# A graph layer's row gathers: one tile in eighteen chunks through ScalarE's DMA queue, four one-hot picks fewer

## The edit

Two edits. `picked_tiles` leaves the second pick out in chunks 24, 72, 120 and 168 as well, so tile 6 of these four is gathered by POOL. And a second row path is added, on ACT's queue: in nine chunks (38, 56, ... 182) tile 6 is fetched by 128 DMAs of one row each. ACT issues eight of them behind its ReLU in each of sixteen chunks, from 18 to 3 chunks ahead of the one that wants the tile, and copies the finished tile into `gathered` at the end of the chunk before.

```diff
-        return [TILES - 2, TILES - 1] if c % 3 == 0 and c % 48 else [TILES - 1]
+        return [TILES - 2, TILES - 1] if c % 3 == 0 and c % 24 else [TILES - 1]
...
+    SLOW_EVERY = 18
+    SLOW_AT_ONCE = 8
+    slow_chunks = list(range(2 * SLOW_EVERY + 2, NC, SLOW_EVERY))
+    slow_steps = {slow_chunks[t] - 1 - s: (t, P - s * SLOW_AT_ONCE - SLOW_AT_ONCE)
+                  for t in range(len(slow_chunks)) for s in range(2, 2 + P // SLOW_AT_ONCE)}
+    slow_steps = {c: (t, r0 + 2 * SLOW_AT_ONCE) for c, (t, r0) in slow_steps.items()}
...
-                if j not in picked_tiles(c) and not (c in row_chunks and j == ROWS_TILE)]
+                if j not in picked_tiles(c) and not (c in row_chunks + slow_chunks and j == ROWS_TILE)]
...
+            sp.dma_start(slow_sources[:, :],
+                         chunk_rows(src)[slow_chunks[0]:NC:SLOW_EVERY, ROWS_TILE * P:(ROWS_TILE + 1) * P]
+                         ).then_inc(s_slow_sources_loaded, 16)
             sp.dma_start(row_sources[:, :],
...
+            def load_slow(t, r0):
+
+                if t == 0 and r0 == 0:
+                    act.wait_ge(s_slow_sources_loaded, 16)
+                    act.wait_ge(s_Y_stored, 16 * stores)
+                if t >= 1 and r0 == 0:
+                    act.wait_ge(s_slow_copied, t)
+                _, ends = nc.values_load_multi_w_load_instructions(
+                    slow_sources[t:t + 1, r0:r0 + SLOW_AT_ONCE], engines=(mybir.EngineType.Activation,), min_val=0,
+                    max_val=N - 1, skip_runtime_bounds_check_because="the ends of edges are nodes")
+                for r, end in zip(range(r0, r0 + SLOW_AT_ONCE), ends):
+                    act.dma_start(slow_tile[r:r + 1, :], Y_rows[bass.ds(end, 1), :]).then_inc(s_slow_landed, 16)
+
+            def copy_slow(c):
+                t = slow_chunks.index(c)
+                act.wait_ge(s_slow_landed, 16 * P * (t + 1))
+                nc.scalar.copy(gathered[c % G][:, ROWS_TILE * D:(ROWS_TILE + 1) * D], slow_tile[:, :]
+                               ).then_inc(s_slow_copied, 1)
...
                 rectify(c)
                 if c + 1 in row_chunks:
                     copy_rows(c + 1)
+                if c + 1 in slow_chunks:
+                    copy_slow(c + 1)
+                if c in slow_steps:
+                    load_slow(*slow_steps[c])
...
                     if c in row_chunks:
                         dve.wait_ge(s_rows_copied, row_chunks.index(c) + 1)
+                    if c in slow_chunks:
+                        dve.wait_ge(s_slow_copied, slow_chunks.index(c) + 1)
```

More of the change, by code:

```diff
@@ L78, in gnn_residual_layernorm_kernel @@
     assert ROWS_EVERY * ROWS_AT_ONCE >= P and len(row_chunks) == len(range(2 * ROWS_EVERY + 1, NC, ROWS_EVERY))
+    SLOW_EVERY = 18
[4 more added lines that the diff above has]
+    slow_steps = {c: (t, r0 + 2 * SLOW_AT_ONCE) for c, (t, r0) in slow_steps.items()}
+    assert not any(c in row_chunks or ROWS_TILE in picked_tiles(c) for c in slow_chunks)
     def gathered_tiles(c):
@@ L138, in gnn_residual_layernorm_kernel @@
         row_sources = sb("row_sources", [len(row_chunks), P], i32)
+        slow_sources = sb("slow_sources", [len(slow_chunks), P], i32)
+        slow_tile = sb("slow_tile", [P, D])
         row_tile = [sb(f"row_tile{u}", [P, D]) for u in range(2)]
@@ L258, in gnn_residual_layernorm_kernel @@
         s_rows_copied = sem("s_rows_copied")
+        s_slow_sources_loaded = sem("s_slow_sources_loaded")
+        s_slow_landed = sem("s_slow_landed")
+        s_slow_copied = sem("s_slow_copied")
         s_edges_T = sem("s_edges_T")
```

## The program it belongs to

```python
features = H[id_Xe[0]]                               # one row of x for each edge
M_in = jnp.concatenate([features, Xe], axis=1)
Y = jax.nn.relu(M_in @ M_W.T + M_b)
Z = jax.ops.segment_sum(Y, id_Xe[1], num_segments=H.shape[0])
H_next = jax.nn.relu(jnp.concatenate([H, Z], axis=1) @ U_W.T + U_b)
x = _layernorm(x + H_next)
```

## Baseline

| | before |
|---|---|
| runs (median) | 1671.68 us |
| profiled execution, its own time | 1672.69 us |
| its span, first to last instruction | 1670.8 us |
| mean granted TensorE clock | 0.994 |
| busy: PE, DVE, POOL, ACT | 1630.3, 1327.9, 1242.5, 322.4 us |

### Profiler output for the unedited kernel

One profiled execution on the slowest core, in us unless ns is written; L12 is line 12 of the kernel. 1 busy time (PEld: TensorE's weight loads), 2 busy tenths in 40 slices (PEclk: granted clock), 3 DMA queues, 4 the chain that ended last, 5 costly groups with the idle time before them and its releaser, 6 DMA issues.

```text
span 1670.8 us, 48392 instructions
## 1 busy us (share of the span) xinstructions
PE 1630.3 (98%) x18304; PEld 1564.1 (94%) x18304; DVE 1327.9 (79%) x1364; ACT 322.4 (19%) x662; POOL 1242.5 (74%) x1323
## 2 busy tenths in 40 slices
PE   5899999999999999999999999999999999999995
PEld 5899999999999999999999999999999999999992
DVE  5787887887888888788788788788778878878873
ACT  4431111111111111111111111111111111111113
POOL 6777777777777777777777777777777777777773
PEclk9999999999999999999999999999999999999997
DMA  7222222222222222222222222222222222222221
GB/s 167 64 65 58 56 66 60 55 66 59 60 60 60 60 59 60 60 60 60 66 60 60 60 60 60 59 61 60 60 59 60 65 55 60 63 57 59 66 43 41
DMA packets 147453, 104.09 MB, mean 62 GB/s; under 512 B 100874, under 2 KB 125418, under 8 KB 147216
## 3 DMA queue, kind: packets, MB, share of 16 engines
q0 software_dynamic: 41568, 42.63, 13.2%
q1 hardware_dynamic: 104530, 56.69, 13.2%
q10 hardware_dynamic: 1118, 1.62, 0.4%
HBM read 97.62 MB, written 3.20 MB: 60 GB/s over the span
## 4 chain that ended last, share of the span: by engine, by line
PE 96%; DVE 1%; ACT 1%; issue 0%; DMA 0%; POOL 0%; DVEq 0%; SPq 0%; POOLq 0%; ACTq 0%
PE p_pick L949 60%; PE p_messages L956 13%; PE p_messages L918 11%; PE p_edges_T L900 7%; PE p_bc L936 3%; PE p_messages L1002 1%; DMA u_stage<-in_L_gnn_U_W_dram 0%; ACT block_start L482 0%; DVE XZ L684 0%; POOL Y L426 0%; PE p_messages L857 0%; PE p_edges_T L868 0%; DVE onehot_src L741 0%; PE p_pick L832 0%; ACT Y_parts L493 0%
## 5 line engine op out<-in xcount | busy, mean ns | idle before, releaser
L399 POOL DMA_INDIRECT gathered<-Y_rows,src_all x1256 | 1185.3, 944 | 383.0 <-issue 379.6
L949 PE MATMUL p_pick<-Y_parts,onehot_src 128*128 128x192 bf16 x12201 | 1037.8, 246 | 0.4 <-DVE onehot_src L741 0.4
L949 PEld LDWEIGHTS p_pick<-Y_parts,onehot_src 128*128 128x128 bf16 x12201 | 1012.6, 98 | 10.6 <-issue 0.7
L741 DVE TENSOR_TENSOR onehot_src<-p_dve,block_start 128x6272 bf16<-128x6272 int16 x249 | 847.1, 3421 | 6.5
L508 ACT COPY edges_T<-p_edges_T 128x512 f32<-128x512 f32 x196 | 114.5, 584 | 1174.3 <-PE p_edges_T L900 1174.3
L956 PE MATMUL p_messages<-onehot,messages 128*64 128x72 f32 x3126 | 237.5, 229 | 2.0 <-ACT messages L528 2.0
L956 PEld LDWEIGHTS p_messages<-onehot,messages 128*64 128x64 f32 x3126 | 208.5, 137 | 25.6 <-ACT messages L528 2.5
L918 PE MATMUL p_messages<-w_edges,edges_T 128*128 128x128 f32 x1564 | 213.0, 279 | 4.9 <-ACT edges_T L508 4.8
L918 PEld LDWEIGHTS p_messages<-w_edges,edges_T 128*128 128x128 f32 x1564 | 190.7, 192 | 6.2 <-ACT edges_T L508 3.4
L705 DVE TENSOR_REDUCE gathered<-p_pick 128x64 f32<-128x192 f32 x249 | 86.9, 349 | 92.6 <-PE p_pick L949 92.6
L696 DVE SCALAR_TENSOR_TENSOR onehot<-p_dve,base,dst_all 128x576 f32<-128x576 f32 x195 | 157.4, 807 | 0.0
(11 more groups left out here) (101 smaller groups left out, 203.0 us busy)
## 6 DMA issues: line engine op xcount, KB each, us to landing
edges<-in_edge_attr_dram SPq DMA_DIRECT2D x190, 192.0 KB
row_tile<-Y_rows SPq DMA_DIRECT2D x1920, 0.2 KB
gathered<-Y_rows,src_all POOLq DMA_INDIRECT x1256
edges<-in_edge_attr_dram SPq DMA_DIRECT2D x191, 64.0 KB
Y_rows<-Y SPq DMA_DIRECT2D x6, 256.0 KB
out_dram<-Y SPq DMA_DIRECT2D x6, 256.0 KB
edges<-in_edge_attr_dram SPq DMA_DIRECT2D x5, 256.0 KB
xb<-in_x_dram SPq DMA_DIRECT2D x1, 768.0 KB
```

What stands on the lines that cost most here:

```text
L399: nc.gpsimd.indirect_dma_start(out=gathered[c % G][0:parts, j * D:(j + 1) * D], out_offset=None, in_=table, in_offset=bass.IndirectOffsetO ...
L741: nc.vector.tensor_tensor(onehot_src[k % SLOTS][:, :, :], sources.unsqueeze(1).to_broadcast([P, NW, P]), block_start[:, :, :], ALU.is_equa ...
L949: last = nc.tensor.matmul(p_pick[k % 2][:, 0:3 * D], onehot_src[k % SLOTS][:, b, :], Y_parts[:, b, :], start=(b == 0), stop=(b == NW - 1))
```

## Timing with the edit

The kernel now needs 0.54% less time.

The changed kernel takes 1663.03 us (median of 4 runs, 1662.21 to 1663.30), the kernel before, run beside it, 1672.09 us (4 runs, 1670.69 to 1673.19). The ratio is 0.9946, with a 95% interval of 0.9932 to 0.9960. The forecast was 1664.2 us. The profiled execution took 1663.13 us, its span is 1660.9 us.

A forecast was written before the change was run, and what follows sets the result against it. PE and POOL's gathers were taken as balanced bounds. PE's 17.0 us less 9.3 of new waits saves 7.7: 1672.69 becomes 1665.0, the median 1.0 lower, stated as 1664.2 us; range 1662.5 to 1666.7, widened to 1661.0 to 1669.5 for 8 in 10.

The forecast's parts named there:

- POOL and PE level, and POOL late next: Chunk loop: both chains balanced; with PE 17.0 and POOL 6.2 us shorter, POOL sets the pace from chunk 120.
- Five gathers at 1.249: POOL: 1256 gathers from the table become 1251, one every 1.249 us, taking 6.2 us off its chain.
- The unused lead of 1.44 us: Last chunk: time from POOL's last gather ending to DVE's add reading it falls from 2.84 to 1.4 us, 1.44 gained.
- The clock: Rival on PE: TensorE's clock falls in the new waits, leaving a gain under 0.2%, say 1669 us; chance 0.09.
- 9.3 us come back as PE's waits: PE, chunk loop: of 17.0 us saved by four fewer picks, 9.3 return as waits for POOL's gathers.
- DVE waits some 9 us: DVE, ahead of the add of `gathered`: waits of some 9 us, nearly all past chunk 120.
- ACT's rows cost nothing: ACT, after the ReLU: eight row DMAs take 4.4 us, hidden in 5.58 us of idle time, costed at nothing.
- ACT becomes the bound: Slower rival: from 0.71 us a row ACT sets the time; at 0.83, some 140 us more, about 1800; chance 0.10.

The follow-up runs named there:

- The picks alone: Kernel before with second picks of chunks 24, 72, 120 and 168 left out, no tiles on ACT, POOL gathering those four: 1675.42 us, ratio 1.0019.
- the rows alone: Changed kernel with the old rule for the picks, so only the nine tiles on ACT's queue are new: 1673.60 us, 1.0007 of the kernel before.
- three times the rows: Changed kernel with every row DMA on ACT issued three times, two into tiles nobody reads, 24 a chunk: 1870.06 us, 1.1185 of the kernel before.
- twice the rows: Changed kernel with every row DMA on ACT issued twice, the second into a tile nobody reads: 1662.30 us, 0.9940 of the kernel before.
- The sixteen separate rows: Changed kernel with 20 tiles on ACT's queue, sixteen rows a chunk, and chunk 108 without its second pick: 1681.38 us, 1.0058 of the kernel before.

## Afterwards

### Why the prediction was right, and where its steps were off

*POOL and PE level, and POOL late next: right.* The forecast was 7.7 us at the last add; it came 7.44 us earlier. The picks alone and the rows alone show that both halves are needed, as the working said.

*Five gathers at 1.249: right* (6.24 of 6.47 us; the first gather from the table also started 0.45 us earlier, at 57.60).

*The unused lead of 1.44 us: mis-sized.* It gave 0.97. Where DVE waited at the end, the add started 1.58 us behind the gather, not 1.4; and chunk 195's add, at 1.87, did not wait for its gather but came after chunk 194's work, with PE's sums at 2.18 in place of 1.21 us. From add to add it was 3.98 us, 3.02 before. My working held that chunk 195's last gather would be what comes last; it was those sums.

*The clock: a rival that came true in small.* PE's 5.41 us of idle time are followed by matmuls at near half the speed, granted clock 0.50 in place of 1.00, about 1.0 us (2.18 - 1.21) on the path. Over the loop itself the clock stayed at 1.00, as forecast.

*9.3 us come back as PE's waits: right in the sum, wrong in place.* 2.64 us are spread over 824 to 1616 us and 5.41 stand in one wait at chunk 194, together 8.05; in the kernel before PE had no idle time in that window and 0.20 at that place. I had spread them from chunk 120 on.

*DVE waits some 9 us: wrong by a factor of nine.* It waited 84.7 us for gathers. The step that failed equated DVE's waits with PE's. DVE had idle time of its own, and 71.0 us of old waits went as the new ones came; 84.7 - 71.0 = 13.7 is what is new. Nor are they "nearly all past chunk 120": of the 65.6 us, 18.0 (18 of 46 waits) lie before 1000 us, about where chunk 120 begins.

*ACT's rows cost nothing: right, with more room than forecast.* Eight took 3.2 us plus 0.07 in front, not 4.4: the read of row numbers (0.72 us) ran while the `match` and the ReLU were still at work, so the 1.17 us in front was not there. That ACT becomes the bound from about 0.71 us a row was worked out for POOL's mean pace; three times the rows gave 1870 us, in line with it, and twice the rows cost nothing although they overran the short chunks. The sixteen separate rows show that the mean is not to be used up: with a cycle as long as the average chunk, PE already waited.

The Trainium skill describes a descriptor generator that two sequencers share and lock (Perfetto Trace Analysis, section "DMA Instruction — HWDGE (DVE, Sync)"). These runs show no cost of it: SP's rows are 224/228/304 ns with or without ACT's, its sets of twelve took 4.84 us at the median and up to 5.2 in both kernels, and eight on ACT take 0.40 us apart, not 0.456.

*The span: an item that I did not have.* Of 9.9 us, 7.44 came from the chunk loop, and some 2.5 from POOL's DRAIN at the end, which I did not list. Without it the time would have been some 1665.6, by my estimate, and the forecast, 1664.2, 1.4 low instead of 1.2 high. So that it came this near owes something to luck; that it lay in the range does not.

### What to carry to other kernels

Two chains that run level must be shortened together: here each half was worth nothing or less, and both gave nine microseconds, seven of them up to the output. To see which is the nearer, measure the lead of the producer at several places of the run, since the busy share of a saturated gather queue (75%) hides that it is full. And judge work put into an engine's idle time by the engine's whole cycle against the average period, with room left, not by the idle time of the shortest one: sixteen DMAs of 5.81 us overran the shortest chunk and cost nothing, sixteen of 6.60 us made the cycle as long as the average chunk and the kernel slower than before.

### What the runs showed of the hardware

- POOL's closing DRAIN lasts 5.3 to 11.5 us, and ended 2.9 to 9.1 us behind the issue of the last output DMA. It differs from kernel to kernel (one profile of each), it lies within the span, and the number of gathers does not set it.
- A row DMA is 235 ns on ACT's queue and 228 on SP's, and neither slows the other visibly: a set of twelve on SP took 4.84 us at the median and up to 5.2 both before, with no rows on ACT, and in the changed kernel.
- ACT's read of eight row numbers into registers (0.72 us, from 802.21) runs while the ACTIVATE ahead of it (802.42 to 803.02) still works.
- After 5.41 us without a matmul, the next sixteen matmuls took 2.18 us, at a granted clock of 0.50, where they took 1.21 behind a gap of 0.20 us.
